# Row maxima transposed in fp32 and split after the transpose; the smallest branch's softmax sums on GpSimd

### Which function is being tuned?

```python
q, v = (t[0], t[1])                       # windows, heads, ws*ws, 2
attn = softmax(einsum('nhic,nhjc->nhij', q, q), axis=-1)
out = einsum('nhij,nhjc->nhic', attn, v)
...
outs = [_branch(y[:, i*c3:(i+1)*c3], WS >> 2 - i, HEADS) for i in range(3)]   # ws 2, 4, 8
out = einsum('oc,bchw->bohw', w_out, concatenate(outs, axis=1)) + b_out
```

### What was edited?

The row maxima are reduced into head-major order and are turned as fp32, twice, into the two halves of one PSUM bank. ScalarE's copy rounds both halves to bf16, and VectorE subtracts the rounded low half from the fp32 one. The sign moves into the constant rows of `left` (-1 in place of 1). The denominators of the smallest branch are two additions on GpSimd ahead of the weighted sum, in place of one reduction on VectorE. On VectorE `split_max` moves behind the small branch's maxima.

```diff
             def turn_max(f, k, wp):
                 m = f.mini0 + MINIS * k + wp
-                pe.wait_ge(s.hilo_done, m + 1)
+                pe.wait_ge(s.max_done, f.steps(MINIS * k + wp) + f.NS)
                 pe.wait_ge(s.vmz_ready, m + 1)
-                pe.transpose(ps[:, MISC_B, 0:P // 2].bitcast(BF16), hilo[:, :, :, :].rearrange("p a h b -> p (a h b)"),
-                             ident_b[:, :]).then_inc(s.mt_done, 1)
+                for low in range(2):
+                    mm = pe.matmul(ps[P // 2 * low:P // 2 * (low + 1), MISC_B, 0:P], mx[:, :], ident, start=True, stop=True)
+                mm.then_inc(s.mt_done, 1)
...
-                act.activation(mt[:, :], ps[:, MISC_B, 0:P // 2].bitcast(BF16), ACT.Copy).then_inc(s.mt_copied, 1)
+                act.activation(mt[:, :], ps[:, MISC_B, 0:P], ACT.Copy).then_inc(s.mt_copied, 1)
...
             def weighted_v0(k):
                 pool.wait_ge(s0.exp_done, k + 1)
+                need(pool, s0.num_done, k)
+                pool.tensor_tensor(half0[:, :, :, :], e0[:, :, 0:2, :], e0[:, :, 2:4, :], ALU.add).then_inc(s0.ehalf_done, 1)
+                pool.wait_ge(s0.ehalf_done, k + 1)
+                need(pool, s0.rden_done, k)
+                pool.tensor_tensor(den0[:, :, :], half0[:, :, 0, :], half0[:, :, 1, :], ALU.add).then_inc(s0.den_done, 1)
...
-            def denominators0(k):
-                dve.wait_ge(s0.exp_done, k + 1)
-                dve.tensor_reduce(den0[:, :, :], e0[:, :, :, :].rearrange("p i j w -> p i w j"), AX.X, ALU.add)\
-                    .then_inc(s0.den_done, 1)
...
             def split_max(f, k, wp):
                 m = f.mini0 + MINIS * k + wp
-                dve.wait_ge(s.max_done, f.steps(MINIS * k + wp) + f.NS)
-                need(dve, s.mt_done, m)
-                by_head = mx[:, :].rearrange("p (b h) -> p h b", h=HEADS)
-                dve.tensor_scalar(hilo[:, 0, :, :], by_head, -1.0, None, ALU.mult).then_inc(s.hi_done, 1)
-                dve.wait_ge(s.hi_done, m + 1)
-                dve.scalar_tensor_tensor(out=hilo[:, 1, :, :], in0=by_head, scalar=-1.0, in1=hilo[:, 0, :, :],
-                                         op0=ALU.mult, op1=ALU.subtract).then_inc(s.hilo_done, 1)
+                dve.wait_ge(s.mt_copied, m + 1)
+                low = slice(P // 2, P)
+                dve.tensor_tensor(mt[low, :], ps[low, MISC_B, 0:P], mt[low, :], ALU.subtract).then_inc(s.lo_done, 1)
...
                     if f1 is not None:
                         maxima(f1, k1, wp1, range(f1.early, f1.NS), k0 if wp == 0 else None)
-                        split_max(f1, k1, wp1)
                     if wp == 0 and k0 is not None:
                         for i in range(f1.NS - f1.early - 1, 4):
                             less_max0(k0, i)
+                    if f1 is not None:
+                        split_max(f1, k1, wp1)
                     if wp == 1:
                         fp, kp, _ = mini_before(f, k, 0)
                         if fp is not None:
                             divide(fp, kp)
                     if f2 is not None:
                         maxima(f2, k2, wp2, range(f2.early))
-                    if wp == 1 and k0 is not None:
-                        denominators0(k0)
                     if wp == 2 and k0 is not None:
                         divide0(k0)
```

More of the change, by code:

```diff
@@ L182, in __init__ @@
         self.pv_done = sem("pv_done0")
+        self.ehalf_done = sem("ehalf_done0")
         self.half_done = sem("half_done0")
@@ L208, in __init__ @@
         self.max_done = sem("max_done")
-        self.hi_done = sem("hi_done")
-        self.hilo_done = sem("hilo_done")
+        self.lo_done = sem("lo_done")
         self.mt_copied = sem("mt_copied")
@@ L240, in attention_conv @@
         ident, pair = cst_sb[:, 0:P], cst_sb[:, P:2 * P]
-        ident_b = sb("ident_b", [P, P], BF16)
         br1.vmz_steps, br2.vmz_steps = 0, MINIS * (1 + br1.W)
@@ L279, in attention_conv @@
         mx = sb("mx", [P, B * HEADS])
-        hilo = sb("hilo", [P, 2, HEADS, B], BF16)
         mt = sb("mt", [P, P], BF16)
@@ L353, in place_max @@
             def place_max(f, k, wp):
-                sp.wait_ge(s.mt_copied, f.mini0 + MINIS * k + wp + 1)
+                sp.wait_ge(s.lo_done, f.mini0 + MINIS * k + wp + 1)
                 sp.dma_start(right[wp][MAXROW:P, :].rearrange("o (x t) -> o x t", t=P), mt[:, :]).then_inc(s.max_placed, 16)
@@ L494, in turn_v @@
                 pe.wait_ge(s.yv_ready, f.band0 + k + 1)
-                need(pe, s.mt_copied, f.mini0 + MINIS * k + wp)
+                need(pe, s.lo_done, f.mini0 + MINIS * k + wp)
                 pe.matmul(ps[:, MISC_B, 0:P], yv[:, wp * P:(wp + 1) * P], ident, start=True, stop=True)\
@@ L581, in _ @@
             pe.wait_ge(const_in, CONST_IN)
-            pe.wait_ge(cast_done, 2)
             turn_v(br1, 0, 0)
@@ L861, in weighted_v0 @@
                 pool.wait_ge(s0.pv_done, k + 1)
+                pool.wait_ge(s0.den_done, k + 1)
                 pool.tensor_tensor(half0[:, :, :, :], pv0[:, :, 0:2, :], pv0[:, :, 2:4, :], ALU.add).then_inc(s0.half_done, 1)
@@ L949, in _ @@
             dve.wait_ge(const_in, CONST_IN)
-            dve.tensor_copy(ident_b[:, :], ident).then_inc(cast_done, 1)
             for slot in range(MINIS):
-                dve.memset(left[slot][QROWS:, :, :], 1.0).then_inc(s.ones_set, 1)
+                dve.memset(left[slot][QROWS:, :, :], -1.0).then_inc(s.ones_set, 1)
             dve.wait_ge(s.ones_set, MINIS)
@@ L1008, in maxima @@
                     if step == 0:
-                        need(dve, s.hilo_done, f.mini0 + MINIS * k + wp)
-                    dve.tensor_reduce(mx[:, step * BANK // n:(step + 1) * BANK // n],
+                        need(dve, s.mt_done, f.mini0 + MINIS * k + wp)
+                    here = mx[:, :].rearrange("p (h b) -> p b h", b=B)[:, step * f.TG:(step + 1) * f.TG, :]
+                    dve.tensor_reduce(here,
                                       ps[:, S_BANK + step % 2, :].rearrange("p (x n) -> p x n", n=n), AX.X, ALU.max)\
```

### What did one profiled run look like?

One profiled execution on the slowest core, in us unless ns is written; L12 is line 12 of the kernel. 1 busy time (PEld: TensorE's weight loads), 2 busy tenths in 40 slices (PEclk: granted clock), 3 DMA queues, 4 the chain that ended last, 5 costly groups with the idle time before them and its releaser, 6 DMA issues.

```text
span 498.1 us, 19355 instructions
## 1 busy us (share of the span) xinstructions
PE 369.3 (74%) x8092; PEld 205.4 (41%) x8092; DVE 309.4 (62%) x449; ACT 218.6 (44%) x476; POOL 129.0 (26%) x111
## 2 busy tenths in 40 slices
PE   2036787697787777697878787877878787599896
PEld 0013545464455554432534333434434343344443
DVE  3963346868778689679595576666766654300096
ACT  1105454444655364433354257464564646123211
POOL 7952055243553424616311102002020000000000
PEclk9999689997999999959897799999999999899979
DMA  7373463553445646233223423434234110100006
GB/s 213 113 137 103 85 155 107 119 158 85 109 146 119 178 99 170 65 78 100 67 45 77 123 45 88 129 88 129 64 89 132 42 35 6 49 0 1 0 25 259
DMA packets 88883, 47.72 MB, mean 96 GB/s; under 512 B 66236, under 2 KB 86556, under 8 KB 88700
## 3 DMA queue, kind: packets, MB, share of 16 engines
q1 hardware_dynamic: 88108, 45.74, 35.2%
q10 hardware_dynamic: 720, 1.18, 0.6%
HBM read 28.02 MB, written 17.69 MB: 92 GB/s over the span
## 4 chain that ended last, share of the span: by engine, by line
PE 47%; DVE 24%; issue 13%; ACT 7%; SPq 3%; POOL 2%; DMA 2%; DVEq 1%; ACTq 0%
PE ps L515 11%; DVE mx L1011 10%; PE ps L551 10%; PE ps L663 7%; ACT prob L778 5%; PE ps L572 5%; PE ps L431 4%; PE ps L685 4%; DVE rden L1034 3%; DVE rden L992 2%; PE ps L497 2%; PE ps L464 2%; DVE hilo L1023 2%; SPq L368 2%; DVE hilo L1025 2%
## 5 line engine op out<-in xcount | busy, mean ns | idle before, releaser
L1011 DVE TENSOR_REDUCE mx<-ps 128x8 f32<-128x512 f32 (+1 forms) x216 | 140.2, 685 | 113.4 <-PE ps L515 112.6
L515 PE MATMUL ps<-right,left 126*32 126x256 bf16 (+3 forms) x1728 | 147.1, 341 | 54.0 <-ACT prob L778 17.6
L778 ACT ACTIVATE prob<-ps 128x512 f32<-128x512 f32 x216 | 125.0, 596 | 104.4 <-PE ps L515 102.0
L515 PEld LDWEIGHTS ps<-right,left 126*32 126x32 bf16 (+3 forms) x1728 | 55.5, 106 | 127.3 <-ACT prob L778 38.7
L551 PE MATMUL ps<-prob,vmz 128*24 128x32 f32 (+1 forms) x4608 | 72.1, 216 | 19.9 <-ACT prob L778 12.8
L551 PEld LDWEIGHTS ps<-prob,vmz 128*24 128x24 f32 x4608 | 62.2, 108 | 39.9 <-issue 18.0
L431 PE MATMUL ps<-xband,w_in_sb 96*32 96x192 f32 (+1 forms) x480 | 38.2, 435 | 13.4 <-DMA bn_sb<-in_bn 7.1
L877 POOL TENSOR_TENSOR parts<-yq,ones 128x384 bf16<-128x384 f32 x12 | 13.3, 1111 | 125.5 <-ACT yq L699 118.7
L663 PE MATMUL ps<-omap,w_out_sb 128*128 128x480 f32 (+1 forms) x90 | 36.8, 572 | 4.2 <-DVE omap L1092 4.2
L854 POOL TENSOR_TENSOR e<-yq 128x1536 f32<-128x1536 f32 x6 | 19.7, 3290 | 71.7 <-ACT yq L699 71.7
L1034 DVE RECIPROCAL rden<-ps 128x384 f32<-128x384 f32 x12 | 30.6, 2551 | 10.9 <-PE ps L572 10.9
(11 more groups left out here) (74 smaller groups left out, 329.2 us busy)
## 6 DMA issues: line engine op xcount, KB each, us to landing
xband<-in_xw SPq DMA_DIRECT2D x12, 624.0 KB, 5.2
left<-left_d SPq DMA_DIRECT2D x36, 192.0 KB
right<-right_d SPq DMA_DIRECT2D x288, 24.0 KB
xband<-in_xw SPq DMA_DIRECT2D x6, 702.0 KB, 5.6
left_d<-parts SPq DMA_DIRECT2D x12, 288.0 KB
right_d<-parts SPq DMA_DIRECT2D x12, 288.0 KB
left_d<-parts SPq DMA_DIRECT2D x12, 192.0 KB
right_d<-parts SPq DMA_DIRECT2D x12, 192.0 KB
```

The costliest lines, as they stand in the source:

```text
L515: mm = pe.matmul(ps[n * w:n * w + n, bank, t * HEADS * n:(t + 1) * HEADS * n], left[wp][0:rows, b, n * w:n * w + n], right_view(f, wp)[0:r ...
L778: act.activation(prob[:, step, :], ps[:, T_BANK + step % 2, :], ACT.Exp).then_inc(s.exp_done, 1)
L1011: dve.tensor_reduce(mx[:, step * BANK // n:(step + 1) * BANK // n], ps[:, S_BANK + step % 2, :].rearrange("p (x n) -> p x n", n=n), AX.X, ...
```

### What were the times without the change?

| | |
|---|---|
| median of three runs | 495.83 us |
| span of the profiled execution | 498.1 us |
| TensorE matmuls busy (weight loads) | 369.3 us, 74% (205.4 us, 41%) |
| VectorE busy | 309.4 us, 62% |
| ScalarE busy | 218.6 us, 44% |
| GpSimd busy | 129.0 us, 26% |
| chain that ended last, by engine | TensorE 47%, VectorE 24%, issue 13%, ScalarE 7% |

### What was predicted before the run?

No engine is full: VectorE and TensorE wait for each other in fixed order. About +1.0 us per 4-wide band for five or six bands, about zero in the 8-wide branch, gave +5 to +6 us: 500.5 us, 8 in 10 between 490 and 507.

### Faster or slower?

The kernel now needs 1.7% more time.

The kernel after took 505.11 us (median of four runs, 501.93 to 507.7) against 495.45 us before; the ratio is 1.0167, with a 95% interval of 1.0114 to 1.022, so slower, though not clearly by as much as 2%. Ratios and their intervals are estimated over the fast runs alone (in some executions the granted clock is lower and the time longer) and are not the quotients of the medians given beside them (505.11 to 495.45 is 1.0195). The profiled execution after has a span of 505.9 us; it belongs to the longest of the four runs. Against the 498.1 us of the trace before that is +7.8 us.

What follows compares the result with a forecast made beforehand.

Steps and rivals of the forecast that it cites:

- That the order costs more than the removed work gives: Whole kernel: which VectorE work is delayed counts more than how much goes; slower by over 0.2% given chance 0.60.
- The delay of the reciprocal: Second minitile of a 4-wide band: split_max waits for turn and copy, so the reciprocal starts about 1.9 us later.
- About +1.0 us per band: 4-wide branch: net loss per band from delay, saved wait, longer turn and first minitile, for five or six bands.
- a saved wait: 4-wide branch, turn following the delayed projection: its 0.65 us wait for the split goes, leaving net +1.25 us.
- 0.5 us in the first slot: 4-wide branch, first minitile: split no longer stands ahead of the small branch's maxima, an estimated -0.5 us.
- About zero: 8-wide branch: turn comes directly after the maxima, so the delay is shorter and the saved wait pays for it.
- These nearly cancel: TensorE: 36 longer fp32 turns, some +9 us, against the 12.5 us wait for the split, much of which goes.
- The denominators: VectorE: one denominator sum of 2.9 us per band goes; the following turn's 0.65 us wait was laid to it.
- The way to the other side: Strongest counter-case: projection's delay absorbed before the next maxima, waits and denominator sum off the path, about 489 us; faster 0.30.

### Why was the prediction right in direction and within its range, and where its steps missed?

The main cause: in the second of a band's three slots VectorE has to wait for TensorE's turn of the row maxima and ScalarE's copy before it subtracts the low part, and the division of the band before, which the next projection waits for, stands behind that in program order. Leaving out the low part in that slot alone took the kernel after from a ratio of 1.0167 to 0.965 of the kernel before (480.58 us against 498.4); leaving it out in the other two slots alone left it at 1.0066; adding only the wait to the kernel before cost 11.5 us (510.2 against 498.7 us). This last figure alone would not single out the wait: two fp32 turns, or the GpSimd sums, added to the kernel before cost as much (11 and 12.5 us). What singles it out is that the change's own longer turns and GpSimd sums are still in the kernel of 480.58 us.

**That the order costs more than the removed work gives:** right. VectorE's busy time fell by 31 us and the time rose by 9.7 us, about twice the forecast. The delay of the reciprocal was forecast as 1.9 us; against the last maximum it came 1.7 us later (3.2 us in place of 1.5). TensorE's wait for the division went from 0.91 to 2.33 us in the slots read.

**"About +1.0 us per band" of the 4-wide branch** (the delay less a saved wait, plus the longer turn, less 0.5 us in the first slot): too small, by a factor of 2.5. Four bands took 134.03 us in place of 123.92, +2.5 us each. The whole of it lies in one step, from the turn of a band's second slot to the turn after it. Sums over these four bands, read from the starts of the turns (us):

| | before | after | no low part in the second slot |
|---|---|---|---|
| the four steps from a second slot's turn to the next | 37.5 | 47.6 | 32.1 |
| the other eight steps | 86.5 | 86.5 | 86.7 |

This step grew by 2.5 us per band where +1.5 was forecast for it. The 0.5 us taken off for the first slot, for which no row was given, did not show: the other steps kept their length. The sum followed the delay as a shift of idle time and left out TensorE's clock. Three windows over the same four bands show it (us, busy us of each engine with the number of instructions, granted clock as a share of 2.4 GHz, DMA share, GB/s). The kernel before:

```profile
84.64:208.56 123.92, 93.21 (x3132) 62.92 (x3132) 96.97 (x134) 63.24 (x141) 53.73 (x34) 0.96 0.49 124
```

The kernel after:

```profile
82.93:216.96 134.03, 103.19 (x3168) 69.50 (x3168) 80.12 (x117) 63.42 (x141) 63.82 (x41) 0.87 0.46 115
```

The kernel after without the low part in the second slot:

```profile
80.39:199.05 118.66, 93.99 (x3168) 62.33 (x3168) 79.65 (x114) 63.17 (x141) 62.57 (x41) 0.97 0.52 130
```

Against the kernel before, TensorE's time without a matmul in these bands stayed the same (30.7 and 30.8 us). The 10 us are busy time: 2.8 of them are the longer turns (5.5 us in place of 2.7), the other 7 go with the lower granted clock (0.87 against 0.96).

The last two of the three run the same 3168 matmuls. With the wait they are busy for 103.19 us, without it for 93.99: 9.2 us of the 15.4 between them are the same work at a lower granted clock (0.87 against 0.97), the other 6.2 us are idle. With no low part in any slot the same matmuls were busy for 96.18 us:

```profile
82.84:201.49 118.65, 96.18 (x3168) 63.68 (x3168) 75.41 (x107) 63.48 (x141) 62.43 (x41) 0.94 0.51 129
```

So the clock's share of the 15.4 us is an estimated 7 to 9 us. In one second slot of the kernel after TensorE waited for the division from 184.76 to 187.09 us. Three single microseconds, one of them in this wait:

```profile
186.00:187.00 1.00, 0.00 (x0) 0.00 (x0) 0.81 (x4) 0.00 (x0) 0.00 (x0) 1.00 0.69 154
...
190.00:191.00 1.00, 1.00 (x20) 0.57 (x16) 0.00 (x0) 0.00 (x0) 0.00 (x0) 0.50 0.84 256
...
192.00:193.00 1.00, 0.55 (x48) 0.36 (x41) 0.20 (x1) 0.99 (x3) 0.00 (x0) 1.00 0.31 68
```

The clock was at the full level through the wait and at the half level, 1.2 GHz, from 189 to 192 us; a projection that took 0.93 us before took 1.51 there. It had been at the half level from 175 to 178 us as well, after TensorE had stood idle for 1.93 us. That the wait lowers the clock rests on these profiles, in which clock and wait go and come together; the clock was not changed by itself. Executions of one kernel differ in it too: over whole executions it was 0.918 to 0.947 in the kernel before on one chip, 0.926 to 0.944 in the kernel after (the profiled one has the lowest), and without the low part in the second slot 0.961 to 0.968 in three of four and 0.937 in the fourth, which took 492.2 us.

**"About zero" in the 8-wide branch, as the saved wait for the split pays for the delay:** missed. Three bands took 98.00 us in place of 93.49: two lost 1.0 us each, the third 2.5. The saved wait was there: at the turn of a third slot, TensorE no longer loses 1.00 us to the split. But it was given back in the next slot. The timeline of the kernel before, from that turn to the next second pass:

```profile
311.60 0.23 PE L506 MATMUL ps<-ident_b,hilo 128*128 128x128 bf16 x1 [1.00 <-DVE hilo L1025]
...
313.36 1.43 SPq L351 DMA_DIRECT2D right_d<-parts  x3
...
314.94 0.62 SPq L356 DMA_DIRECT2D right<-mt  x1
...
318.45 0.11 PEld L515 LDWEIGHTS ps<-right,left 128*64 128x64 bf16 x2 [0.33 <-DMA right<-mt]
```

The kernel after at the same place:

```profile
312.84 0.39 PE L505 MATMUL ps<-cst_sb,mx 128*64 128x128 f32 x4
...
315.79 1.43 SPq L349 DMA_DIRECT2D right_d<-parts  x3
...
317.37 0.62 SPq L354 DMA_DIRECT2D right<-mt  x1
...
320.88 0.41 PE L514 MATMUL ps<-right,left 128*64 128x512 bf16 x2 [1.08 <-DMA right<-mt]
```

The placement of the maxima is issued behind the writes of the next band's parts in the same queue, and these did not become earlier. From issue to the second pass it takes 3.5 us in both. So the earlier turn only makes TensorE wait 1.08 us for the placement. What is left in the first two bands is the delay of the division in the second slot: the step from its turn to the next went from 10.13 us (322.15 to 332.28) to 11.19 us (324.31 to 335.50). In the third band the step with the placement grew too, from 10.31 us to 12.79: TensorE waited 1.72 us for the placement there, and from 387 to 390 us the granted clock was 0.51.

**"These nearly cancel", the longer turn against the saved wait:** missed, as far as sums over the span tell. The longer turns were taken as some 9 us and added 7.5 us of busy time (16.0 in place of 8.5). The 12.5 us of TensorE's waits for the split went, but its waits for the placed maxima rose by 8.9 us, from 5.0 to 13.9. That leaves about 4 us of cost; it was not tested as one.

**The denominators:** taken as mostly hidden, with 0.65 us per band to win. Put on GpSimd alone, in the kernel before, they made it 12.5 us slower (511.21 against 498.7 us), and in the place read GpSimd's later products lay on the old split and stretched its two instructions from 0.22 and 0.27 us to 3.18 and 1.85 us. TensorE's wait for the split rose from 12.5 to 20.5 us over the span, 8.0 of the 12.5 us; the rest was not traced to a wait. The change escapes that: its 36 subtractions took 0.294 to 0.297 us each.

**The way to the other side, about 489 us if the delay were absorbed:** too cautious. Without the low part in the second slot, and so without the delay, the rest of the change gives 480.58 us, 17 to 18 us under the kernel before. How these divide between VectorE's freed time and the split that no longer meets GpSimd was not separated; the old split took 26.4 us in the kernel before, some 9 more than 36 times the medians of its two instructions (0.217 and 0.268 us).

The forecast of 500.5 us came as near to 505.1 as it did partly by luck, because misses cancelled: both branches lost more than forecast (+10.1 us in four bands and +4.5 in three), while the two bands between them, for which no gain was forecast, gave 5.75 us back.

### What carries over to other kernels?

When an operation is moved behind another engine's result, look at what stands behind it in its engine's program order: here the subtraction itself takes 0.3 us, but the 2.2 us wait ahead of it held up a 2.6 us division that another engine needed. A wait that goes in one place may come back at the next, here at a DMA that is issued behind other writes; follow the saved time to the next wait before it is counted. And parts of a change need not add up: the GpSimd sums cost 12.5 us beside the old split, yet the kernel that has them with the new split, and no low part ahead of the division, is 17 us faster than before.

### What did the hardware show that was not expected?

VectorE's small fp32 to bf16 instructions on SBUF were held until a GpSimd instruction beside them ended: with the GpSimd sums added to the kernel before, 3.18 us in place of 0.22, and in the kernel before itself 1.80 us in place of 0.27:

```profile
145.07 1.81 POOL L862 TENSOR_TENSOR half<-pv 128x768 f32<-128x768 f32 x1
...
145.16 1.80 DVE L1025 SCALAR_TENSOR_TENSOR hilo<-mx,hilo 128x64 bf16<-128x64 f32 x1
```

The subtraction that reads one operand from PSUM took 0.294 to 0.297 us all 36 times, in a kernel with more GpSimd work (138.1 us in place of 129.0); the one at 183.25 us ran wholly beside a GpSimd addition (182.62 to 183.63). The Trainium skill, on the page "SBUF — State Buffer", section "Who interferes with whom", says that a VectorE instruction with two SBUF inputs contends with a GpSimd instruction that reads SBUF, that tensor_scalar can enter a mode that does too, and that an instruction with at most one SBUF input outside these modes does not. The trace agrees, with 1.80 us for the instruction with two SBUF inputs, 3.18 us for the tensor_scalar and 0.295 us for the one with a single SBUF input.

The granted clock of TensorE went with VectorE's wait ahead of the division: 0.87 over four bands with it, 0.97 without it, at the same 3168 matmuls, of whose 15.4 us of difference only 6.2 are idle time. It did not go with TensorE's idle time as a whole, which is 30.7 us over these bands in the kernel before (0.96) and 30.8 us in the kernel after (0.87). It fell beside another wait too: 3132 matmuls of four bands were busy for 93.21 us at 0.96 in the kernel before, and for 100.07 us at 0.87 with the GpSimd sums added to it, where TensorE waits longer for the split. With only VectorE's wait added to the kernel before it was 0.93, in the shortest of five executions. What in these waits lowers it was not tested.
